# TensorE transposes the sorting net's words behind the last layer's products instead of between second and last layer

### Which function is being tuned?

```python
edge_sum = jax.ops.segment_sum(edge_attr, edge_index[0], num_segments=x.shape[0])
inputs = jnp.concatenate([x, edge_sum], axis=1)        # 128 + 128
h = jax.nn.elu(inputs @ W0 + b0)
h = jax.nn.elu(h @ W2 + b2)
out = h @ W3 + b3                                      # 128
x = _layernorm(x + out, axis=-1)
```

### What does the change do?

In the steps that have a transpose of the net, the list `beside` gets one more empty entry, so that `turn_net` stands behind layer 3 and not behind layer 2. VectorE's program is not touched.

```diff
                 elif c - SORT_AT in TURNED:
-                    beside = [lambda: None, lambda: turn_net(TURNED.index(c - SORT_AT))]
+                    beside = [lambda: None, lambda: None, lambda: turn_net(TURNED.index(c - SORT_AT))]
```

### What did one profiled run look like?

How to read it: one execution, slowest core, us unless ns; L and a number is a source line. 1 busy time by engine, 2 the same in 40 slices (tenths; PEclk the granted TensorE clock), 3 DMA queues, 4 the chain that set the end, 5 groups by cost and what they waited for, 6 DMA issues and landing times.

```text
span 545.1 us, 10035 instructions
## 1 busy us (share of the span) xinstructions
PE 509.5 (93%) x2881; PEld 363.1 (67%) x2881; DVE 459.0 (84%) x1216; ACT 418.5 (77%) x1534; POOL 372.5 (68%) x311
## 2 busy tenths in 40 slices
PE   7798889888997999999999999999999999999980
PEld 4466566565675767777777777777777777777670
DVE  7988888898899888898888988887888888888781
ACT  4788778878885888778778778787877877877770
POOL 6787777777744787778777777777675443333355
PEclk8999999999998999999999999999999999999996
DMA  5678989888775997776666665544445343332121
GB/s 161 189 211 247 284 264 276 262 240 248 224 245 167 272 255 207 211 200 188 187 187 184 189 180 168 143 144 136 127 135 146 122 129 118 95 105 85 57 81 51
DMA packets 87756, 96.98 MB, mean 178 GB/s; under 512 B 26403, under 2 KB 56595, under 8 KB 87703
## 3 DMA queue, kind: packets, MB, share of 16 engines
q1 hardware_dynamic: 58375, 70.67, 41.8%
q0 software_dynamic: 28896, 25.29, 19.0%
q10 hardware_dynamic: 432, 0.39, 0.2%
HBM read 58.10 MB, written 45.04 MB: 189 GB/s over the span
## 4 chain that ended last, share of the span: by engine, by line
PE 71%; DVE 15%; ACT 6%; issue 5%; POOLq 1%; POOL 1%; DMA 1%; SPq 0%; DVEq 0%; ACTq 0%
PE z_ps L663 16%; PE z_ps L664 16%; PE l_ps L617 15%; PE l_ps L653 14%; PE side_ps L579 4%; PE l_ps L628 4%; DVE h L1022 3%; DVE e L1020 3%; DVE o_sb L1053 3%; ACT sq L760 2%; PE side_ps L645 2%; DVE net L904 1%; DVE net L905 1%; ACT e L743 1%; ACT xT L731 1%
## 5 line engine op out<-in xcount | busy, mean ns | idle before, releaser
L663 PE MATMUL z_ps<-center,xT 128*128 128x128 f32 (+1 forms) x986 | 191.1, 276 | 3.5 <-DVE o_sb L1053 3.4
L664 PE MATMUL z_ps<-w3c,h 128*128 128x128 f32 (+1 forms) x986 | 190.8, 275 | 0.0
L760 ACT ACTIVATE sq<-z_ps 128x128 f32<-128x128 f32 (+1 forms) x493 | 129.8, 280 | 77.4 <-PE z_ps L664 77.0
L663 PEld LDWEIGHTS z_ps<-center,xT 128*128 128x128 f32 (+1 forms) x986 | 155.1, 191 | 45.0 <-issue 42.0
L487 POOL DMA_INDIRECT out_dram<-pair_edge,target_i x100 | 121.5, 1215 | 92.1 <-issue 87.8
L468 POOL DMA_INDIRECT pair_edge<-pairs_dram,edge_i x100 | 124.7, 1247 | 43.0 <-issue 29.9
L664 PEld LDWEIGHTS z_ps<-w3c,h 128*128 128x128 f32 (+1 forms) x986 | 149.5, 192 | 0.0
L458 POOL DMA_INDIRECT x_early<-in_x_dram,src_i x100 | 123.0, 1230 | 32.4 <-issue 30.2
L653 PE MATMUL l_ps<-h,w 128*128 128x512 f32 (+1 forms) x248 | 128.6, 600 | 0.3 <-DVE h L1022 0.3
L738 ACT ACTIVATE e<-l_ps,bias 128x512 f32<-128x512 f32 (+1 forms) x150 | 102.5, 684 | 21.2 <-PE l_ps L653 14.8
L1022 DVE SCALAR_TENSOR_TENSOR h<-l_ps,neg_bias,e 128x512 f32<-128x512 f32 (+1 forms) x150 | 111.2, 741 | 5.3
(11 more groups left out here) (144 smaller groups left out, 465.7 us busy)
## 6 DMA issues: line engine op xcount, KB each, us to landing
out_dram<-o_sb SPq DMA_DIRECT2D x98, 256.0 KB, 3.9
x_sb<-x_items_dram SPq DMA_DIRECT2D x97, 256.0 KB, 4.4
pairs_dram<-x_early SPq DMA_DIRECT2D x25, 250.0 KB
keyB<-key_rows_dram SPq DMA_DIRECT2D x25, 250.0 KB, 4.6
pairs_dram<-in_edge_attr_dram SPq DMA_DIRECT2D x24, 256.0 KB
x_early<-in_x_dram,src_i POOLq DMA_INDIRECT x100, 5.1
pair_edge<-pairs_dram,edge_i POOLq DMA_INDIRECT x100, 4.6
out_dram<-pair_edge,target_i POOLq DMA_INDIRECT x100
```

The costliest lines, as they stand in the source:

```text
L663: T.matmul(z, xT[:, c % X, j * q:(j + 1) * q], center[:], start=True, stop=False)
L664: mm = T.matmul(z, h2[:, c % H, j * q:(j + 1) * q], w3c[:], start=False, stop=True)
L760: t = A.activation(sq[0:q, c % 2, j, :], z_ps[c % Z][0:q, j * P:(j + 1) * P], ACT.Square, scale=float(P) ** -0.5, accum_out=ssq[0:q, r % R ...
```

### How fast was the old version?

| | |
|---|---|
| median of 3 runs | 548.86 us |
| the profiled execution | 546.92 us, span 545.1 us |
| TensorE (PE) busy | 509.5 us, 93% |
| VectorE (DVE) busy | 459.0 us, 84% |
| ScalarE (ACT) busy | 418.5 us, 77% |
| GpSimd (POOL) busy | 372.5 us, 68% |
| mean granted clock of TensorE | 0.981 |
| transposes of the net, first and last start | 40.4 us, 138.8 us |

### What happened to the run time?

The kernel now needs 0.51% less time.

| | before | after |
|---|---|---|
| first comparison, 20 runs each | 547.61 us | 544.47 us, ratio 0.9949 (0.993 to 0.9969) |
| second, 17 and 6 runs | 547.79 us | 543.08 us, ratio 0.991 (0.9877 to 0.9942) |
| third, 29 and 12 runs | 547.41 us | 546.05 us, ratio 0.9974 (0.995 to 0.9998) |
| profiled execution, its span | 546.92 us, 545.1 us | 542.0 us, 540.0 us |
| TensorE, VectorE, ScalarE busy | 509.5, 459.0, 418.5 us | 511.5, 459.6, 417.6 us |

The kernel became faster by 0.3% to 0.9%. The median differences are 3.1, 4.7 and 1.4 us; 7 us were forecast. Runs that took over 1.5% more than the fastest of their kernel are left out of the ratios but not of the medians.

What follows compares the result with a forecast made beforehand. The prediction took a loop between the engines, not a full engine, to set the sorting stretch's pace. About three quarters of TensorE's 9.3 us wait, 7 us, should be gained: 542.0 us, range 538.0 to 548.0 us.

Steps and rivals of the forecast that it cites:

- the one step that it worked through: In the sort at 66.68 us: transpose behind layer 3, whose products start some 1.4 us earlier; new wait about 0.3 us.
- Nothing was added: In the sorting stretch the change adds no work: the same 14 transposes of about 0.33 us run.
- the sum: Sorting stretch: TensorE gives up at most 9.3 us, VectorE at most 10.1; about three quarters gained, 7 us.
- short waits of VectorE for the transposes: In the sort, new VectorE waits of a few tenths of a us each take part of what is not gained.
- TensorE running close to full: In the sort, TensorE, busy 90.7 of 100 us, takes part of what is not gained; no separate size given.
- Carried to the end: Behind the sort items keep their order, so the time gained should last to the end, TensorE being busiest.
- The way to the other side: In the sort each transpose comes 1.8 us later, VectorE waits 11 us in all: about 553 us; slower by over 0.5%: 0.08.

### Why was the prediction right in direction and too high in size?

**What made the kernel faster, shown.** TensorE had waited 9.3 us, in 6 waits between 40 and 140 us, for VectorE to end a group of the sorting net before it could transpose the words, and the eight products of layer 3 stood behind that transpose. With the transpose behind layer 3 this wait is gone. ScalarE's wait for `z_ps` fell from 19.5 to 11.2 us and VectorE's for ScalarE from 10.1 to 4.7 us. The prediction had said so: in the one step that it worked through, layer 3 was to start some 1.4 us earlier, and ScalarE's idle time there fell from 2.50 to 1.03 us. Nothing was added, as it had said: VectorE's busy time is 459.6 us against 459.0 us. Three kernels with the old place of the transpose and another edit beside it took 118.1 to 118.6 us for items 0 to 28, as the kernel before did (118.63 us), so the 3 to 5 us are the change's.

**The step that failed is the sum.** The prediction took 7 us as the gain, three quarters of the 9.3 us, a share for which it gave no reason, and put the rest to short waits of VectorE for the transposes and to TensorE running close to full. The measured gain is 3.1 us (ratio 0.9949), in two later comparisons 4.7 and 1.4 us. Up to the end of the sort the profiles show 5.4, 4.8 and 3.1 us.

**The term it left out: input loads.** TensorE now waits 2.7, 3.9 and 5.0 us in the stretch for `x_sb`, where it had not waited at all; more of that wait went with less gain. VectorE's waits for the transposes, which the prediction did name, are 1.2, 1.2 and 2.6 us, against about 2 us that were set aside. The sum of both new waits is 3.9, 5.1 and 7.6 us, and 9.3 less these is 5.4, 4.2 and 1.7 us, beside 5.4, 4.8 and 3.1 us found in the same profiles; the waits overlap, so the sum is rough, but it has the size and the order.

**Why the loads are late.** Each load stands in a queue behind other transfers, and that queue has two causes of delay: its own instructions, and its waits for GpSimd's gathers. SyncE's queue issues loads, output stores and both stores of the edge pairs (the rows that GpSimd has gathered, and the edges' attributes) one behind another. Here it is in the profile after (start, duration, instruction):

```profile
93.82 0.43 SPq L382 DMA_DIRECT2D out_dram<-o_sb  x1
94.37 0.50 SPq L400 DMA_DIRECT2D pairs_dram<-in_edge_attr_dram  x1
94.91 0.55 SPq L395 DMA_DIRECT2D pairs_dram<-x_early  x1
95.50 3.37 SPq L375 DMA_DIRECT2D x_sb<-x_items_dram  x1
98.91 0.86 SPq L382 DMA_DIRECT2D out_dram<-o_sb  x1
99.89 0.50 SPq L400 DMA_DIRECT2D pairs_dram<-in_edge_attr_dram  x1
100.43 0.65 SPq L375 DMA_DIRECT2D x_sb<-x_items_dram  x1
```

There are only 0.04 to 0.12 us between two instructions here. From 40 to 140 us of this kernel, the 17 loads right behind a store of gathered rows (`pairs_dram<-x_early`) held the queue for 1.3 to 4.2 us, in the median 3.2 us; the 6 right behind a store of attributes took 0.65 to 0.75 us. The chain of waits of the same kernel has four such loads between 80 and 130 us; one of them is the load at 95.50 us, released to TensorE at 103.78 us:

```profile
95.50 8.28 DMA x_sb<-x_items_dram
103.78 0.04 issue
103.83 1.12 PE l_ps L617 x2
```

The profile names ScalarE's copy into `xT` as what most of these loads wait for, but the load at 95.50 us is that of item 25 and needs the copy of item 21, which was over at about 89 us. From 40 to 140 us every load began 1.1 us or more after the copy that it needed. Between 60 and 130 us this queue's instructions take 64.9 of 70 us in the kernel before and 63.7 us after: it was nearly full before the change, which the prediction did not look at, as TensorE then waited for none of it. The same queue in the kernel before:

```profile
101.67 0.99 SPq L375 DMA_DIRECT2D x_sb<-x_items_dram  x1
102.71 0.43 SPq L382 DMA_DIRECT2D out_dram<-o_sb  x1
103.25 0.50 SPq L400 DMA_DIRECT2D pairs_dram<-in_edge_attr_dram  x1
103.79 0.60 SPq L395 DMA_DIRECT2D pairs_dram<-x_early  x1
104.44 4.55 SPq L375 DMA_DIRECT2D x_sb<-x_items_dram  x1
```

The second cause is GpSimd's gathers:

```profile
92.85 1.21 POOL L458 DMA_INDIRECT x_early<-in_x_dram,src_i  x1 [0.30 <-issue]
94.36 1.21 POOL L458 DMA_INDIRECT x_early<-in_x_dram,src_i  x1 [0.30 <-issue]
```

It starts a gather every 1.51 us, four to a group, and SyncE stores one group in 1.5 steps, so that a step cannot be shorter than 4 x 1.51 / 1.5 = 4.03 us for long. From item 8 to item 23 a step took (128.61 - 63.93) / 15 = 4.31 us before and (124.37 - 63.84) / 15 = 4.04 us after; in the two later profiles of the change it took 4.13 and 4.18 us. At 4.03 us the 28 steps from item 0 to item 28 would take 112.8 us, which is 5.8 us less than before: an estimate of the room that there was, and less than the 7 us forecast.

TensorE itself would allow a little more. Its busy time in these 15 steps (length, then PE, PEld, DVE, ACT, POOL, clock, DMA share, GB/s), before and after:

```profile
63.93:128.61 64.68, 58.30 (x317) 38.64 (x317) 55.81 (x182) 50.94 (x190) 51.66 (x43) 1.00 0.88 262
```

```profile
63.84:124.37 60.53, 57.96 (x314) 38.76 (x313) 55.79 (x183) 50.08 (x183) 48.64 (x40) 1.00 0.89 266
```

That is 3.9 us of work in a step in both, so that even with every wait gone a step could not be much shorter than 3.9 us.

What the runs show of the two causes is this. With the attribute stores taken out of the stretch, the queue's instructions fell to 44.9 us, and the step was still 4.03 us, with 27.4 us of SyncE's waiting for gathers: there the gathers set the step. With the stores of the gathered rows three steps later SyncE's waiting for gathers was gone, the step fell to 3.94 us, and TensorE still waited 3.6 us for loads, with the queue's instructions at 65.6 of 70 us: there the loads were late without any wait for gathers. How short a step the queue allows is not shown. From item 8 to item 23 its instructions filled 94% of the time at 4.31, at 4.04 and at 3.94 us a step alike, so their length moves with the pace and is no fixed need. What fixes the long issue of a load is open too. The median behind a store of gathered rows was 3.2 us with the change alone, 2.6 us with a quarter of each load and 1.6 us without the attribute stores, so the other traffic has a part in it; the 16 DMA engines were busy 0.88 of this stretch, and no run tells the queue's limit from theirs. Less data alone did not help: with a quarter of each load TensorE's wait for inputs was 3.2 us and the time the same, while SyncE waited 15.7 us for the gathers. Nor is the moment from which a load may be issued the cause: with a fifth input buffer the wait was 4.3 us. A kernel with both causes taken away was not tried.

The Trainium skill, "DMA: Bandwidth & Descriptors", section "Queues, rings and completion order", says that SyncE's transfers go to one row of rings, and that each DMA engine takes the descriptors of a ring in their order. No run here shows the order within a ring; the trace shows the step before it, SyncE's instructions one behind another with at most 0.12 us between them in the rows above.

**Carried to the end?** The prediction said that the gain up to the sort would be kept. In the first profile it is: 5.4 us at item 28 and, counted in the same way from item 0, 6.4 us at the last scaling; in the second it is too, 4.8 and 5.6 us. In the third it is not: 3.1 us at item 28 and 1.0 us at the last. TensorE's granted clock between 140 and 200 us, a mean in which 1.00 is 2.4 GHz throughout, was 1.00 in the first two and 0.94 in the third. In the kernel before it was 0.97:

```profile
140.00:200.00 60.00, 56.16 (x308) 39.58 (x306) 55.48 (x145) 48.46 (x182) 38.30 (x31) 0.97 0.79 232
```

0.03 of 60 us is 1.8 us, and 0.8 to 1.1 us came and 2.1 us went. So a part of the spread between the three comparisons may lie in the clock there; three profiles do not show more than that. With the gathered rows stored later, TensorE waited 3.9 us for the sorted words behind the sort: of 7.0 us ahead at item 23 it had 4.4 us at item 28 and 0.7 us at the last scaling, in the one execution that was profiled. The plain change showed no such wait in its three profiles.

**The base.** The forecast of 542.0 us stood on 548.86 us, the median of 3 runs; over 20 runs the kernel before takes 547.61 us. So the total of 544.47 us lies 2.5 us from the forecast where the gain is 3.7 us short of it; the difference is the base, and luck. The way to the other side that was named, each transpose 1.8 us late and 11 us of waiting, did not come: VectorE's waits are 1.2 to 2.6 us, because TensorE did get ahead.

### What carries over to other kernels?

An instruction that waits for another engine holds everything behind it in its own engine's order: put the wait behind work that others need, where its own reader has the time. Before taking such a wait as the gain, look at each other supplier (a DMA queue's own timeline, a gather engine's rate) and work out where it can be done how long a step it allows: here the gathers allowed 4.03 us where the step took 4.31 us, and the queue that brings the inputs was already full to 94%, though no wait of TensorE named either. And align two traces by one instruction that both have once an item: it shows where a gain is made and where it is given back, which sums over the span do not.

### What did the runs show of the hardware?

- A load of 256 KB on SyncE's queue took 0.65 to 0.75 us to issue right behind a store of attributes (512 rows of 512 bytes), and 3.2 us in the median right behind a store of gathered rows (500 rows of 512 bytes from 125 partitions). Cutting the load to a quarter left 2.6 us in the median of 16; without the attribute stores in the stretch it was 1.6 us.
- The profile's releaser of SyncE's loads was ScalarE in 30.4 us of waits from 40 to 140 us, though every load there began 1.1 us or more after the copy that it needed, the one at 95.50 us 6.5 us after it. It was the queue's own time.
- In the kernel before with the attribute stores moved behind the sort, DMA's share between 170 and 200 us rose from 0.83 to 1.01 and the whole took 561.06 us: 12 us more than the 548.70 us of the kernel before on the same chip, for the same transfers at another time.
